# One pass of the last layers for all eight row tiles, a wider first range, and TensorE's products put at other points

### What is the reference?

```python
w = einsum('bf,of->bo', wfts, ft_w) + ft_b        # (1024, 4)
b = einsum('bf,of->bo', bfts, ft_w) + ft_b        # (1024, 4)
acc = stm * concat([w, b], 1) + (1 - stm) * concat([b, w], 1)
l1_x = clip(acc, 0, 1)                            # (1024, 8)
l2_x = clip(l1_x @ l1_w.T + l1_b, 0, 1)
return l2_x @ l2_w.T + l2_b                       # (1024, 1)
```

### Which lines change?

All eight tiles now go through the mixing and the two layers once, after the last product. Two tiles share a group of 32 partitions, so each small tile is 64 columns wide (`GN`) and not 32; the product with `mix[1]` is 256 columns wide and not 128, and the output leaves in one DMA. ACT's and POOL's steps for tiles 0 to 3 are gone. Range 0 (blocks 0 to 29) of half 1 is one product of 256 columns over all tiles, where it was two of 128. Four portions of eight blocks of half 0 (`KEPT`) are put off until 1, 3, 4 and 5 pieces of half 1 are turned. The first products of half 0 no longer begin with six tiles; in that place stands a loop of 24 turns of two products into `p_y` (`WARM`), whose results nothing reads. DVE's transposes, the pieces and the order of the loads are the same.

```diff
-SPREAD = ((0, 20), (20, 20), (40, 20), (60, 10), (70, 10))
-STEPS = (*((FIRST_PIECES - 1 + i, first, blocks, 0, HALF_T) for i, (first, blocks) in enumerate(SPREAD)),
+KEPT = ((1, 48, 8), (3, 56, 8), (4, 64, 8), (5, 72, 8))
+SPREAD = ((30, 15), (45, 15), (60, 10), (70, 10))
+STEPS = (*((FIRST_PIECES + i, first, blocks, 0, HALF_T) for i, (first, blocks) in enumerate(SPREAD)),
+         (FIRST_PIECES + HALF_T, *RANGES[0], 0, TILES),
          *((FIRST_PIECES + (i + 1) * HALF_T, first, blocks, HALF_T, HALF_T)
-           for i, (first, blocks) in enumerate(RANGES)))
-FIRST_DONE = len(SPREAD) - 1
-X1_FIRST, X2_FIRST, Y_FIRST = range(FIRST_DONE + 2, FIRST_DONE + 5)
-AHEAD_B, AHEAD_T = 24, 6
+           for i, (first, blocks) in enumerate(RANGES) if i > 0))
+WARM, WARM_T = 24, 5
 W_SPLIT = 8
 W_BLOCKS = BLOCKS // W_SPLIT
 GROUPS = HALF_T
-GN = Q
+GN = 2 * Q
 PAIRS = GROUPS * NQ
...
-        halves = out.rearrange("(h b r) o -> h b (r o)", h=2, r=Q)
+        by_pair = out.rearrange("(h b r) o -> b h (r o)", h=2, r=Q)
...
-            sp.dma_start(halves[1], y_out[1][:]).then_inc(stored, 16)
-            sp.wait_ge(first_stored, 16)
+            sp.dma_start(by_pair, y_out[:].rearrange("b (h r) -> b h r", h=2)).then_inc(stored, 16)
...
-            pool.wait_ge(first_copied, 1)
-            nc.gpsimd.tensor_tensor(mixed[1][:, 0:N // 2], b_sums[:], mix[1][:, 0:N // 2],
-                                    ALU.mult).then_inc(first_mixed, 1)
...
-            act.wait_ge(y_first_ready, 1)
-            act.dma_start(halves[0], y_out[0][:]).then_inc(first_stored, 16)
...
             dve.wait_ge(b_summed, 1)
             dve.wait_ge(mix_ready, 2)
-            nc.vector.tensor_tensor(mixed[1][:, N // 2:N], acc[1][:, N // 2:N], mix[1][:, N // 2:N],
+            nc.vector.tensor_tensor(mixed[1][:], acc[1][:, 0:N], mix[1][:],
                                     ALU.mult).then_inc(b_mixed, 1)
 
             dve.wait_ge(x1_sum, 1)
-            nc.vector.tensor_scalar(x1[1][:], p_x1[1][:, 0:GN], 0.0, 1.0, ALU.max, ALU.min).then_inc(x1_ready, 1)
+            nc.vector.tensor_scalar(x1[:], p_x1[:, 0:GN], 0.0, 1.0, ALU.max, ALU.min).then_inc(x1_ready, 1)
             dve.wait_ge(x2_sum, 1)
-            nc.vector.tensor_scalar(x2[1][:], p_x2[1][:, 0:GN], 0.0, 1.0, ALU.max, ALU.min).then_inc(x2_ready, 1)
+            nc.vector.tensor_scalar(x2[:], p_x2[:, 0:GN], 0.0, 1.0, ALU.max, ALU.min).then_inc(x2_ready, 1)
             dve.wait_ge(y_sum, 1)
-            nc.vector.tensor_scalar(y_out[1][:], p_y[1][0:PAIRS, 0:GN], cols[0:PAIRS, C_L2B:C_L2B + 1], None,
+            nc.vector.tensor_scalar(y_out[:], p_y[0:PAIRS, 0:GN], cols[0:PAIRS, C_L2B:C_L2B + 1], None,
                                     ALU.add).then_inc(y_ready, 1)
...
+            def add_groups(side):
+                by_group = mixed[side][:].rearrange("p (a g r) -> p g a r", g=GROUPS, r=Q)
+                for g in range(GROUPS):
+                    last = nc.tensor.matmul(p_x1[g * Q:(g + 1) * Q, 0:GN], cols[:, C_SEL:C_SEL + Q], by_group[:, g],
+                                            start=side == 0, stop=side == 1)
+                return last
+            def layer1():
+                for g in range(GROUPS):
+                    part = slice(g * Q, (g + 1) * Q)
+                    last = nc.tensor.matmul(
+                        p_x2[part, 0:GN],
+                        l1_diag[part, g * NQ:(g + 1) * NQ].rearrange("p q h -> p (q h)"), x1[part, :],
+                        start=False, stop=True)
+                return last
             pe.wait_ge(w_ready, 2 * NQ)
             for group in range(2):
                 pe.wait_ge(rows_turned, (group + 1) * TILES - 1)
...
                 pe.wait_ge(rows_turned, (group + 1) * TILES)
                 multiply_rows(group, 1).then_inc(unit_done, 1)
 
-            pe.wait_ge(tiles_turned, AHEAD_T)
-            multiply(0, 0, AHEAD_B, 0, AHEAD_T)
+            pe.wait_ge(tiles_turned, WARM_T)
+            with pe.Fori(0, WARM):
+                for j in range(2):
+                    nc.tensor.matmul(p_y[j * Q:(j + 1) * Q, 0:WARM_T * Q],
+                                     w_diag[:, j].rearrange("p q s o -> p (q s o)"),
+                                     raw[0][:, 0:WARM_T, j * Q:(j + 1) * Q], start=True, stop=True)
             pe.wait_ge(tiles_turned, TILES)
-            multiply(0, AHEAD_B, HALF_B // 2 - AHEAD_B)
-            multiply(0, 0, AHEAD_B, AHEAD_T, TILES - AHEAD_T)
+            multiply(0, 0, HALF_B // 2)
             pe.wait_ge(tiles_turned, TILES + 1)
-            multiply(0, HALF_B // 2, HALF_B // 2).then_inc(unit_done, 1)
-            def add_groups(h, side, start=False, stop=False):
-                for g in range(GROUPS):
-                    t = h * HALF_T + g
-                    last = nc.tensor.matmul(p_x1[h][g * Q:(g + 1) * Q, 0:GN], cols[:, C_SEL:C_SEL + Q],
-                                            mixed[side][:, t * Q:(t + 1) * Q], start=start, stop=stop)
-                return last
-            def layer1(h):
-                for g in range(GROUPS):
-                    part = slice(g * Q, (g + 1) * Q)
-                    last = nc.tensor.matmul(
-                        p_x2[h][part, 0:GN],
-                        l1_diag[part, g * NQ:(g + 1) * NQ].rearrange("p q h -> p (q h)"), x1[h][part, :],
-                        start=False, stop=True)
-                return last
-            def layer2(h):
-                return nc.tensor.matmul(p_y[h][0:PAIRS, 0:GN], l2_diag[:], x2[h][:], start=True, stop=True)
+            multiply(0, HALF_B // 2, KEPT[0][1] - HALF_B // 2)
+            for pieces, first, blocks in KEPT:
+                pe.wait_ge(tail_turned, pieces)
+                multiply(0, first, blocks)
+            pe.wait_ge(cols_ready, 1)
+            pe.wait_ge(w_mixed, 1)
+            add_groups(0)
+            pe.wait_ge(l1_ready, 1)
+            pe.wait_ge(l2_ready, 1)
 
             for i, (pieces, *part) in enumerate(STEPS):
-                if i == X1_FIRST:
-                    pe.wait_ge(w_mixed, 1)
-                    pe.wait_ge(first_mixed, 1)
-                    pe.wait_ge(cols_ready, 1)
-                    pe.wait_ge(mix_ready, 2)
-                    add_groups(0, 0, start=True)
-                    add_groups(0, 1, stop=True).then_inc(x1_first_sum, 1)
-                    add_groups(1, 0, start=True)
-                    pe.wait_ge(l1_ready, 1)
-                    add_l1_bias(0)
-                if i == X2_FIRST:
-                    pe.wait_ge(x1_first_ready, 1)
-                    layer1(0).then_inc(x2_first_sum, 1)
-                if i == Y_FIRST:
-                    pe.wait_ge(l2_ready, 1)
-                    pe.wait_ge(x2_first_ready, 1)
-                    layer2(0).then_inc(y_first_sum, 1)
-                if i == FIRST_DONE + 1:
-                    pe.wait_ge(first_copied, 1)
                 pe.wait_ge(tail_turned, pieces)
-                last = multiply(1, *part, last=i in (FIRST_DONE, len(STEPS) - 1), after=i > FIRST_DONE)
-                if i == FIRST_DONE:
-                    last.then_inc(first_summed, 1)
+                last = multiply(1, *part, last=i == len(STEPS) - 1)
             last.then_inc(b_summed, 1)
             pe.wait_ge(b_mixed, 1)
-            add_groups(1, 1, stop=True).then_inc(x1_sum, 1)
+            add_groups(1).then_inc(x1_sum, 1)
             pe.wait_ge(x1_ready, 1)
-            layer1(1).then_inc(x2_sum, 1)
+            layer1().then_inc(x2_sum, 1)
             pe.wait_ge(x2_ready, 1)
-            layer2(1).then_inc(y_sum, 1)
+            nc.tensor.matmul(p_y[0:PAIRS, 0:GN], l2_diag[:], x2[:], start=True, stop=True).then_inc(y_sum, 1)
 
 
 def kernel(r_wfts, r_bfts, r_stm, L0_rec_ft_w, L0_rec_ft_b, L0_rec_l1_w, L0_rec_l1_b, L0_rec_l2_w, L0_rec_l2_b):
```

More of the change, by code:

```diff
@@ L119, in evaluate @@
         w_sums = sb("w_sums", [P, N])
[L120 to L126, removed]
+        x1 = sb("x1", [P, GN])
+        x2 = sb("x2", [P, GN])
+        y_out = sb("y_out", [PAIRS, GN])
         acc = [ps(f"acc{s}", [P, 512]) for s in range(SIDES)]
@@ L131, in evaluate @@
         p_l1w = ps("p_l1w", [P, 512])
-        p_x1 = [p_stm, ps("p_x1", [P, 512])]
-        p_x2 = [p_l1w, ps("p_x2", [P, 512])]
-        p_y = [p_cols, ps("p_y", [P, 512])]
+        p_x1 = ps("p_x1", [P, 512])
+        p_x2 = ps("p_x2", [P, 512])
+        p_y = ps("p_y", [P, 512])
         first_loaded = [sem(f"first_loaded{half}") for half in range(2)]
@@ L162, in evaluate @@
         w_mixed = sem("w_mixed")
-        first_summed = sem("first_summed")
-        first_copied = sem("first_copied")
-        first_mixed = sem("first_mixed")
         b_summed = sem("b_summed")
         b_mixed = sem("b_mixed")
[L168 to L177, removed]
         x1_sum = sem("x1_sum")
@@ L356, in _ @@
                                  start=True, stop=False)
[L358 to L362, removed]
```

(2 more changed lines are left out.)

### Where does the old version spend its time?

The page is one execution under the profiler, slowest core; times in us unless marked ns, Lnnn a source line. Parts: engine busy times, 40 slices in busy tenths (PEclk is TensorE's granted clock), DMA queues, the critical chain, the costliest instruction groups (busy, mean ns, idle before and its releaser), DMA issues.

```text
span 109.7 us, 2657 instructions
## 1 busy us (share of the span) xinstructions
PE 52.9 (48%) x1236; PEld 44.6 (41%) x1236; DVE 91.7 (84%) x61; ACT 14.8 (13%) x20; POOL 8.1 (7%) x14
## 2 busy tenths in 40 slices
PE   0003920000039959000029995723989706998771
PEld 0004810000039958000029994702556305988550
DVE  0003599999999957989899999999999999999941
ACT  0404999900000000000000000010000000001000
POOL 8903000000000000000000000020000000001120
PEclk9999999999999999995555599679599985589999
DMA  3999999999999999999999999999999999999500
GB/s 71 388 432 466 418 426 455 418 440 448 388 455 426 431 440 396 446 418 411 422 422 418 417 429 420 426 417 429 412 412 411 412 406 405 397 396 387 166 4 1
DMA packets 6474, 42.20 MB, mean 385 GB/s; under 512 B 800, under 2 KB 2336, under 8 KB 4160
## 3 DMA queue, kind: packets, MB, share of 16 engines
q1 hardware_dynamic: 6368, 41.95, 92.4%
q10 hardware_dynamic: 96, 0.10, 0.3%
HBM read 42.04 MB, written 0.00 MB: 383 GB/s over the span
## 4 chain that ended last, share of the span: by engine, by line
DMA 53%; PE 25%; DVE 12%; SPq 4%; issue 3%; ACT 0%
DMA raw<-wfts 44%; PE acc L367 12%; PE acc L377 11%; DVE raw L304 9%; DMA raw<-bfts 9%; SPq L207 3%; DVE raw L313 3%; SPq L205 1%; PE p_x L403 0%; PE p_l1w L359 0%; PE p_x L410 0%; DVE mixed L327 0%; ACT b_sums L274 0%; PE p_y L417 0%; DVE y_out L335 0%
## 5 line engine op out<-in xcount | busy, mean ns | idle before, releaser
L313 DVE STREAM_TRANSPOSE raw<-raw 128x2560 f32<-128x2560 f32 x16 | 44.1, 2812 | 2.9 <-DMA raw<-wfts 2.9
L304 DVE STREAM_TRANSPOSE raw<-raw 128x2560 f32<-128x2560 f32 (+6 forms) x36 | 45.2, 1326 | 0.2 <-DMA raw<-bfts 0.2
L367 PE MATMUL acc<-raw,w_diag 128*32 128x128 f32 x640 | 23.9, 322 | 33.8 <-DVE raw L313 30.7
L367 PEld LDWEIGHTS acc<-raw,w_diag 128*32 128x32 f32 x640 | 22.4, 132 | 35.0 <-issue 21.2
L377 PE MATMUL acc<-raw,w_diag 128*32 128x128 f32 (+3 forms) x528 | 23.3, 339 | 10.0 <-DVE raw L304 8.9
L377 PEld LDWEIGHTS acc<-raw,w_diag 128*32 128x32 f32 x528 | 17.2, 127 | 15.8 <-DVE raw L304 10.5
L263 ACT COPY w_diag<-w_cols 32x640 f32<-32x640 f32 x8 | 10.4, 1349 | 0.2 <-DVE w_cols L288 0.2
L287 DVE COPY to_all<-small 32x128 f32<-32x128 f32 x1 | 0.2, 215 | 9.5 <-DMA small<-params 9.5
L272 ACT COPY w_sums<-acc 128x256 f32<-128x256 f32 x1 | 0.4, 372 | 49.9 <-PE acc L367 49.9
L342 PE MATMUL p_cols<-small,to_all 32*128 32x38 f32 x2 | 0.6, 402 | 9.9 <-DVE to_all L287 9.9
L236 POOL TENSOR_TENSOR mixed<-w_sums,mix 128x256 f32<-128x256 f32 x1 | 0.7, 724 | 62.0 <-ACT w_sums L272 62.0
(11 more groups left out here) (45 smaller groups left out, 14.4 us busy)
## 6 DMA issues: line engine op xcount, KB each, us to landing
raw<-wfts SPq DMA_DIRECT2D x7, 2560.0 KB, 30.7
raw<-bfts SPq DMA_DIRECT2D x9, 1280.0 KB, 21.1
raw<-bfts SPq DMA_DIRECT2D x6, 640.0 KB, 13.2
raw<-wfts SPq DMA_DIRECT2D x2, 1280.0 KB, 7.3
raw<-bfts SPq DMA_DIRECT2D x4, 480.0 KB, 16.7
raw<-bfts SPq DMA_DIRECT2D x4, 320.0 KB, 15.0
raw<-bfts SPq DMA_DIRECT2D x4, 240.0 KB, 12.2
raw<-bfts SPq DMA_DIRECT2D x4, 160.0 KB, 9.2
```

Source lines behind the costliest of these rows:

```text
L304: return nc.vector.transpose(part, part)
L313: nc.vector.transpose(part, part).then_inc(rows_turned, 1)
L367: done = nc.tensor.matmul(acc[0][j * Q:(j + 1) * Q, group * HALF_T * Q:(group + 1) * HALF_T * Q], w_diag[:, b].rearrange("p q s o -> p (q ...
```

### How long did it take before?

| | before |
|---|---|
| median of 3 runs | 111.14 us (111.09 to 111.26) |
| profiled execution, its own time | 111.53 us |
| its span in the profile | 109.7 us |
| DVE busy | 91.7 us, 84% of the span, 61 instructions |
| PE matmul busy | 52.9 us, 48%, 1236 instructions |
| ACT, POOL busy | 14.8 us, 8.1 us |
| DMA | 42.20 MB, mean 385 GB/s |

### What did the forecast say?

The prediction took DVE's transposes of half 1 to set the time; minus 0.4 us for PE's backlog and plus 0.3 us for the longer last chain made minus 0.1 us, so 111.0 us, range 110.4 to 111.7.

### What happened to the run time?

Change in run time: +0.18%.

The changed kernel takes 111.44 us (median of 19 runs, 111.25 to 111.64), the kernel before 111.18 us in the same comparison (19 runs, 111.01 to 111.58). The ratio is 1.0018, with a 95% interval of 1.0009 to 1.0026: slower by 0.2%.

What follows compares the result with a forecast made beforehand.

Steps and rivals of the forecast that it cites:

- DVE bounds this stretch and is not changed: Half 1: DVE turns 27 pieces without pause from 81.74 us, done at 104.93 us; pieces and loads stay the same.
- PE no longer ends with a backlog: Behind DVE's last transpose: PE should wait for DVE at the end instead of lagging; minus 0.4 us.
- 17 leftover instructions: PE's last run has 27 instructions, the last range gives 10; the rest, worth some 0.6 us, was counted as 0.4 us.
- The chain's price: Last chain, every step doubling its columns: 0.11 us for the mixing product plus seven layer steps; plus 0.3 us.
- ACT's slope: ACT's copy took 372 ns for 256 columns, 266 ns for 128; used to put the wider mixing at about 0.11 us more.
- seven steps at 0.03 us: Last chain: seven steps going from 32 to 64 columns, some 0.03 us more each, estimated by ACT's copy times.
- PE's half clock as a source of the backlog: PE from 91.61 us: 160 instructions in 7.06 us at half clock, named with a 0.73 us stop and small products.
- The strongest way to the other side: Half clock in PE's shorter gaps, costly loop, one range of backlog past DVE's end: 112.1 us; slower overall had 0.27.

### Why was the prediction wrong?

It forecast 111.0 us, slightly faster: minus 0.4 us because PE would no longer end behind DVE, plus 0.3 us for a wider last chain. Measured were 111.44 us against 111.18 us, slower by 0.2% (ratio 1.0018, 1.0009 to 1.0026), inside the range that was given but on the other side of the kernel before.

The main cause of the outcome is the longer last chain. All tiles now go through the mixing and the two layers behind the last product, at twice the columns, where half of that work used to be done earlier by other engines. From the start of the mixing to the end of DVE's last step the chain takes 2.40 us instead of 2.02 us. With that chain alone cut back to its old width (a kernel that leaves out the mixing and the layers for tiles 0 to 3), and all else of the change left in, it took 2.01 us and the kernel 111.03 us, 0.41 us less by the medians and 0.36 us by the ratios to the kernel before.

- **DVE bounds this stretch and is not changed: right.** Its transposes end at 104.83 us in the changed kernel and at 104.93 and 104.83 us in two traces of the kernel before.
- **PE no longer ends with a backlog: right, but worth far less than the 0.4 us in the sum. This is the step that failed.** The prediction took 17 leftover instructions, of the 27 in PE's last run, for lost time. The last ten instructions need DVE's last piece and take 0.64 us from there on at the full clock, so the mixing can't start much sooner than 0.72 us behind it, and the changed kernel starts it there. The first trace of the kernel before has 0.98 us, so at most 0.26 us was to be had. A second trace, of an execution of 111.20 us, has the same 27 instructions in its last run and still 0.72 us: its leftovers were done while DVE turned its last pieces. The first trace came from an execution of 111.53 us, 0.35 us above the median of 111.18 us, and part of its wait was that execution's own. On average the rest of the change gains 0.10 us by the medians and 0.16 us by the ratio: with the narrow chain it is at 0.9986 of the kernel before (0.9973 to 0.9999).
- **The chain's price: right in kind, a little low.** The sum had 0.3 us; the trace shows 0.38 us and the times 0.36 to 0.41 us. The mixing was put at 0.11 us by ACT's slope; on DVE it cost 0.13 us (424 against 292 ns for 128 more columns). The prediction counted seven steps at 0.03 us; there are six, three of PE at 0.05 us and three of DVE at 0.03 us. The Trainium skill, "VectorE: DVE Perf Modes", section "The TRN2 errata", gives VectorE 0.96 GHz and a cost that grows by one cycle per column where no faster mode applies. By that, 128 columns are an estimated 133 ns, and the trace agrees with its 132 ns.
- **PE's half clock as a source of the backlog: right for the kernel before, but small, and the loop and the put-off portions were not needed against it.** Between the two traces of the kernel before, PE's first 160 instructions of half 1 for tiles 0 to 3 took 7.06 and 6.24 us, and the wait was 0.98 and 0.72 us. Of 33 executions of the kernel before, the 14 whose mean granted clock was at most 0.875 have a median of 111.27 us, the 19 with 0.883 or more one of 111.06 us; that goes together and is not a test, but it is the size of what the rest of the change gains. In the change the granted clock between 90 and 98 us is 1.00, where it was 0.50 and then 0.66. Without the loop and the put-off portions it is still 0.69 between 94 and 98 us, and the wait is 0.72 us all the same (111.48 us): what is left of the change, the wide first range and the merged layers above all, was enough for it.
- **The strongest way to the other side (half clock and a dear loop, 112.1 us) did not come.** The loop took 9.57 us for its 24 turns, to 82.83 us, but PE had made up for that by 91.6 us and then waited 1.51 us for DVE.

With the sizes as measured, the sum is 0.38 us for the chain in the traces less 0.10 to 0.16 us for the rest, 0.22 to 0.28 us; measured were 0.20 us by the ratio and 0.26 us by the medians. Both terms had erred to the same side, the gain by far the most.

What stays open is why the two parts alone did worse than the whole: the merged layers alone took 113.22 us, the loop and portions alone 111.93 us. In the one trace of each, of executions of 114.24 and 112.44 us, PE stops for 2.22 and 1.54 us in the last 10 us with work ready. The merged layers with the wide first range, but without loop and portions, had no such stop (111.48 us), so what keeps it away lies in how the products are ordered or counted; 64 more instructions in the changed kernel did not bring a stop back (111.50 us), so a fixed place in PE's instruction stream does not explain it by itself. The traces hold a lead that no experiment tested: late instructions. Every one of the 24 stops that PE's timelines in the eight traces put down to "issue" ends 2.3 to 2.6 us after a packet of some 16 KB starts on the DMA queue that the profile calls "instruction". With the merged layers alone that packet starts at 101.98 us, when PE is about to stop at 102.11 us; with the 64 more instructions it starts at 99.72 us, and PE comes to the same place in its stream, by the count of instructions, only at about 103.3 us, without a stop. What sets the start of a packet is not shown.

### What carries over to other kernels?

Behind the last load, count the chain of small dependent steps first: work that is moved from an earlier, idle stretch into it adds its whole length to the time, here 0.4 us for doubling the chain's columns. A backlog of one engine costs only what reaches beyond the floor that its last inputs set, so subtract that floor before calling leftovers a gain. And look at the time of the profiled execution: one that lies above the median by as much as the gain looked for needs a second trace.

### What was not expected of the hardware?

PE can stop for 0.73 to 2.22 us within the last runs of products though its inputs are ready; the profile calls it "issue". All eight traces also have such a stop near 67 us, of 1.99 to 2.50 us. In two traces of the kernel before, the late stop comes at the same instruction, for 0.73 and 1.08 us; behind the longer one the mixing still started 0.72 us after DVE's last transpose. With the merged layers alone it was 2.22 us, and the granted clock was 0.51 behind it, so that 73 instructions took 3.90 us where 30 take 1.07 us at the full clock. One product of 256 columns over all tiles instead of two of 128 takes 30 instruction pairs off that stretch, and in the changed kernel PE's 100 instructions from 97.26 us on ran through without a stop in 4.74 us.
